# Shorter one-hot row lists, new step numbers, and the value sum between the two score products

## What was changed

One-hots are 128 columns wide instead of 256 and are kept for all four batches of an expert (`places`, 32 blocks); which half of the list a token is in goes into the other operand (`block_vals`: values times a mask for slots below 128 and one for the rest). The list product takes the one-hot block as its weights and 10 value columns, so that the result has list places on partitions; the copy `keep_list` and the transposes `turn_lists` are gone. The four batches' products of an expert stand in one step, on a bank of the pair rotation. Lists, experts and projections of the next batch have new step numbers; the first expert unit starts at step 60 instead of 49. In a step `sum_values(r - 1)` stands between `scores(r, 0)` and `scores(r, 1)`. The statistics of the second norm are taken in each batch's tail of the first layer, and its four normalized batches have a buffer each.

```diff
-LIST0 = SPLIT + 4
-UNIT0, UNIT_STEPS = LIST0 + 25, 12
+LIST_AT = (42, 60, 78, 106, 130, 144, 176, 202)
+LIST_TURN = (51, 69, 88, 115, 139, 153, 185, 211)
+UNIT0, UNIT_STEPS = 60, 12
+FRONT_AT = (24, 25, 32, 33, 41)
...
-            if slot in (1, 6) and 0 <= r < STEPS:
+            if slot in (1, 7) and 0 <= r < STEPS:
                 clock += BLOCK
...
-            if slot == 7 and 0 <= r - 1 < STEPS:
+            if slot == 6 and 0 <= r - 1 < STEPS:
                 clock += VALUES
...
                 dve.wait_ge(S("slot_part"), 2)
+                V.tensor_scalar(block1[:], slot[:], float(P), None, ALU.is_ge)
+                V.tensor_scalar(block0[:], slot[:], float(P), None, ALU.is_lt).then_inc(S("slot_part"), 1)
+                dve.wait_ge(S("slot_part"), 3)
+                V.scalar_tensor_tensor(slot[:], block1[:], -float(P), slot[:], ALU.mult, ALU.add).then_inc(S("slot_part"), 1)
...
+                for blk, mask in enumerate((block0, block1)):
+                    i = V.tensor_tensor(block_vals[:, :, :, :, blk].rearrange("p b k e c -> p (b k e) c"),
+                                        vals[:].rearrange("p b k e c -> p (b k e) c"),
+                                        over(mask[:].rearrange("p b k e -> p (b k e)"), 2, 5), ALU.mult)
...
-                    i = V.tensor_scalar(places[:, k], iota[:], slot[:, b, k, e:e + 1], None, ALU.is_equal)
+                    i = V.tensor_scalar(places[:, b * NBLK + k], iota[:], slot[:, b, k, e:e + 1], None, ALU.is_equal)
...
-                V.tensor_scalar(vals_e[rows, :], b_[rows, 0:K1], 1.0, None, ALU.mult).then_inc(S("list_kept"), 1)
...
-                    m = M(o[32 * b:32 * b + 8, 0:K1], vals[:, b, k, e, :], places[:, k], start=(k == 0), stop=(k == NBLK - 1),
+                    m = M(ps[:, list_bank[0], 10 * b:10 * b + 10], places[:, b * NBLK + k],
+                          block_vals[:, b, k, e].rearrange("p j c -> p (j c)"), start=(k == 0), stop=(k == NBLK - 1),
...
-                    m = nc.tensor.transpose(o[:, j * P:(j + 1) * P], vals_e[:, j * P:(j + 1) * P], ident[:])
...
+                dve.wait_ge(S("x1_ready"), 2 * b + 3)
+                stats(b)
...
-                    if n and b >= 2:
-                        dve.wait_ge(S(f"xn_stored{b % 2}"), 16)
...
                 if piece == UP:
-                    for q in range(4):
-                        up(u, q)
-                        feed(s, 2 + q)
+                    for q2 in range(2):
+                        up(u, 2 * q2)
+                        up(u, 2 * q2 + 1)
+                        feed(s, 3 + 2 * q2)
+                if 0 <= r - 1 < STEPS:
+                    sum_values(r - 1)
+                feed(s, 6)
                 if 0 <= r < STEPS:
                     scores(r, 1)
-                feed(s, 6)
-                if 0 <= r - 1 < STEPS:
-                    sum_values(r - 1)
                 feed(s, 7)
                 if piece == DOWN:
                     for j in range(4):
                         down(u, j, s)
                         feed(s, 8 + j)
+                if e >= 0:
+                    for b in range(B):
+                        list_rows(e, b, s)
+                        feed(s, 8 + b)
...
-                if part in (1, 5, 9, 13):
-                    list_rows(e, part // 4)
-                if part == 14:
-                    turn_lists(e)
```

More of the change, by code:

```diff
@@ L60, in unit_at, with one_hots_at @@
     return (u, piece) if 0 <= u < UNITS else (-1, -1)
+def one_hots_at(s):
+    for e in range(E):
+        if s in range(LIST_AT[e], LIST_AT[e] + 8, 2):
+            return e, (s - LIST_AT[e]) // 2
+    return -1, -1
 def list_at(s):
-    e, piece = (s - LIST0) // (2 * UNIT_STEPS), (s - LIST0) % (2 * UNIT_STEPS)
-    return (e, piece) if 0 <= e < E else (-1, -1)
+    return LIST_TURN.index(s) if s in LIST_TURN else -1
 def feed_table():
@@ L78, in feed_table @@
         for slot in range(1, SLOTS):
-            if slot in (1, 6) and 0 <= r < STEPS:
+            if slot in (1, 7) and 0 <= r < STEPS:
                 clock += BLOCK
-            if slot in (2, 3, 4, 5) and piece == UP:
-                clock += FOUR
-            if slot == 7 and 0 <= r - 1 < STEPS:
+            if slot in (3, 5) and piece == UP:
+                clock += 2 * FOUR
+            if slot == 6 and 0 <= r - 1 < STEPS:
                 clock += VALUES
-            if slot in (8, 9, 10, 11) and piece == DOWN:
+            if slot in (8, 9, 10, 11) and (piece == DOWN or list_at(s) >= 0):
                 clock += FOUR
@@ L91, in feed_table @@
             clock += FOUR
-        if list_at(s)[1] in (1, 5, 9, 13, 14):
-            clock += FOUR
-        if b < B and s % 64 in (18, 19, 34, 35, 44):
+        if b < B and s % 64 in FRONT_AT:
             clock += 2 * FOUR
@@ L117, in first_pair, with pair_after_scores @@
         piece, b = unit_at(q)[1], q // 64 + 1
-        n += 2 * (0 <= q - LAG < STEPS) + 2 * (piece == UP) + (piece == DOWN) + (piece == TURN)
-        n += b < B and q % 64 in (18, 19, 34, 35, 44)
+        n += 2 * (0 <= q - LAG < STEPS) + 2 * (piece == UP) + (piece == DOWN) + (list_at(q) >= 0) + (piece == TURN)
+        n += b < B and q % 64 in FRONT_AT
         n += q - LAG >= 67 and (q - LAG - 67) % 64 == 0
     return n
+def pair_after_scores(s):
+    return 4 + 2 * ((first_pair(s) + 2 * (s >= LAG)) % 2)
 def mixed_layers(nc, t, out):
@@ L228, in mixed_layers @@
         sin = sb("sin", [P, T])
-        acc_tok = sb("acc_tok", [P, T])
-        acc_bf = sb("acc_bf", [P, T], BF16)
-        silu_bf = sb("silu_bf", [P, T], BF16)
+        places = sb("places", [P, B * NBLK, P], BF16)
         x_rows = [sb(f"x_rows{i}", [P, 4, D]) for i in range(2)]
@@ L258, in mixed_layers @@
         w2 = [sb(f"w2_{i}", [P, HID // P, D]) for i in range(2)]
-        iota = sb("iota", [P, K1], BF16)
+        iota = sb("iota", [P, P], BF16)
         tok_pos = sb("tok_pos", [P, B, NBLK, 2], BF16)
@@ L263, in mixed_layers @@
         prest = sb("prest", [P, B, NBLK, E])
-        vals = sb("vals", [P, B, NBLK, E, 8], BF16)
-        vals_e = sb("vals_e", [P, K1])
+        vals = sb("vals", [P, B, NBLK, E, 5], BF16)
+        block1 = sb("block1", [P, B, NBLK, E], BF16)
+        block0 = sb("block0", [P, B, NBLK, E], BF16)
+        block_vals = sb("block_vals", [P, B, NBLK, E, 2, 5], BF16)
         row_f = sb("row_f", [P, E * 2, B])
@@ L271, in mixed_layers @@
         y_out = [sb(f"y_out{i}", [P, 4, D]) for i in range(2)]
-        places = acc_tok[:].bitcast(BF16).rearrange("p (k c) -> p k c", k=NBLK)
+        acc_tok = places[:, 0:2 * NBLK].bitcast(F32).rearrange("p k c -> p (k c)")
+        acc_bf = places[:, 2 * NBLK:3 * NBLK].rearrange("p k c -> p (k c)")
+        silu_bf = places[:, 3 * NBLK:4 * NBLK].rearrange("p k c -> p (k c)")
+        xn1 = [xn[0][:], xn[1][:]] + [s1[:, i].rearrange("p (k d) -> p k d", k=NBLK) for i in range(2)]
         rot_k = [big[0][:, 2 * i:2 * i + 2].rearrange("p j c -> p (j c)") for i in range(2)]
@@ L352, in _ @@
                 sp.wait_ge(S("xn_ready"), B + b + 1)
-                sp.dma_start(xn_dram[b * T:(b + 1) * T].rearrange("(k p) d -> p k d", p=P), xn[b % 2][:]).then_inc(S(f"xn_stored{b % 2}"), 16)
+                sp.dma_start(xn_dram[b * T:(b + 1) * T].rearrange("(k p) d -> p k d", p=P), xn1[b]).then_inc(S(f"xn_stored{b % 2}"), 16)
             def store_rows(b, i):
@@ L400, in load_acc @@
                 sp.wait_ge(S("acc_bf_ready"), b)
-                sp.dma_start(acc_tok[:].rearrange("p (k d) -> p k d", k=NBLK),
+                sp.dma_start(acc_tok.rearrange("p (k d) -> p k d", k=NBLK),
                              acc_dram[b * T:(b + 1) * T].rearrange("(k p) d -> p k d", p=P)).then_inc(S("acc_loaded"), 16)
@@ L418, in _ @@
                 if G + 1 < GROUPS:
[L419 to L422, removed]
                     load_ops(G + 1)
                 move_tops(G)
+                if G % 4 == 1 and G // 4 + 1 < B:
+                    store_rows(G // 4 + 1, 0)
+                    store_rows(G // 4 + 1, 1)
                 if G >= GROUPS - 3:
@@ L537, in finish @@
                 pool.wait_ge(S("silu_ready"), b + 1)
-                gp.tensor_tensor(s1[:, b], s1[:, b], silu_bf[:], ALU.mult).then_inc(S("sg1_ready"), 1)
+                gp.tensor_tensor(s1[:, b], s1[:, b], silu_bf, ALU.mult).then_inc(S("sg1_ready"), 1)
                 pool.wait_ge(S("sg1_ready"), b + 1)
@@ L560, in _ @@
                 if b < B:
-                    if s % 64 == 20:
+                    if s % 64 == FRONT_AT[1] + 1:
                         front(b, 0)
-                    if s % 64 == 36:
+                    if s % 64 == FRONT_AT[3] + 1:
                         front(b, 1)
-                    if s % 64 == 46:
+                    if s % 64 == FRONT_AT[4] + 2:
                         values(b)
@@ L744, in gates @@
                 act.wait_ge(S("acc_loaded"), 16 * b + 16)
-                A(acc_bf[:], acc_tok[:], ACT.Copy).then_inc(S("acc_bf_ready"), 1)
```

(106 more changed lines are left out.)

3 lines of the change are left out of this document (removed).

## The program it belongs to

```python
xn = _layernorm(x, axis=-1)
attn = softmax(einsum('bhqd,bhkd->bhqk', q, k) * scale)      # 4 x 16 heads, 1024 x 1024
s = einsum('bhqk,bhkd->bhqd', attn, v) @ Wo.T + bo
g_, m = top_k(probs_transposed, k)                           # k = 256 per expert and batch
xin = xb[mb]                                                 # rows gathered by the list m
h = gelu(xin @ w1[e]) @ w2[e]                                # 128 -> 512 -> 128
out = zeros.at[flat_idx].add(g_[..., None] * h)              # rows scattered back
x = x + s * silu(out)
```

## Baseline

| | before |
|---|---|
| median of the runs | 1924.36 us |
| the profiled execution's own time, and its span | 1931.39 us, 1929.2 us |
| busy: PE, DVE, ACT, POOL | 1527.5, 1486.4, 978.4, 628.3 us |
| chain that ended last | PE 46%, DVE 29%, issue 13%, ACT 10% |
| maxima on VectorE, L1137 | 1024 of mean 684 ns; 174.4 us idle before them, 169.3 of it for PE L1575 |
| exponentials on ScalarE, L711 | 512 of mean 1026 ns; 262.1 us idle before them, 260.2 of it for PE L1585 |
| max_scores on TensorE, L1575 | 268.7 us busy; 98.8 us idle before them, 95.3 of it for DVE L1137 |
| value sums on TensorE, L1597 | 286.4 us busy; 8.2 us idle before them |
| stretch 1100 to 1250 us: PE, DVE, ACT busy | 127.40, 117.16, 89.77 us of 150; granted clock 0.97 |
| stretch 1400 to 1550 us: PE, DVE, ACT busy | 132.09, 115.86, 92.39 us of 150; granted clock 0.97 |

### Profiler output for the unedited kernel

One profiled execution on the slowest core, in us unless ns is written; L12 is line 12 of the kernel. 1 busy time (PEld: TensorE's weight loads), 2 busy tenths in 40 slices (PEclk: granted clock), 3 DMA queues, 4 the chain that ended last, 5 costly groups with the idle time before them and its releaser, 6 DMA issues.

```text
span 1929.2 us, 21755 instructions
## 1 busy us (share of the span) xinstructions
PE 1527.5 (79%) x7332; PEld 566.3 (29%) x7336; DVE 1486.4 (77%) x2322; ACT 978.4 (51%) x986; POOL 628.3 (33%) x363
## 2 busy tenths in 40 slices
PE   4877886788779767546678987888888898999886
PEld 4322332233224322331122322332323232332211
DVE  4499769958994997789888877787878787877741
ACT  1444445345425543200346674656665666667677
POOL 0066226604650563210232225153224523221200
PEclk9899999998999899755789998999999999999988
DMA  5044014303420441130021112122111221111101
GB/s 155 1 174 152 22 59 159 132 0 107 155 87 0 154 153 65 37 109 1 18 62 51 33 29 40 32 47 67 38 26 23 65 68 21 36 30 35 18 13 55
DMA packets 65581, 121.99 MB, mean 63 GB/s; under 512 B 9422, under 2 KB 35030, under 8 KB 65366
## 3 DMA queue, kind: packets, MB, share of 16 engines
q1 hardware_dynamic: 52956, 108.32, 17.7%
q0 software_dynamic: 12544, 12.59, 4.1%
HBM read 99.26 MB, written 23.72 MB: 64 GB/s over the span
## 4 chain that ended last, share of the span: by engine, by line
PE 46%; DVE 29%; issue 13%; ACT 10%; SPq 1%; DVEq 0%; DMA 0%; ACTq 0%
DVE top L1137 10%; PE ps L1597 9%; PE ps L1575 7%; ACT big L711 5%; PE ps L1585 4%; DVE acc_tok L1108 3%; PE ps L1646 3%; PE ps L1656 3%; DVE hs L864 3%; PE ps L1313 3%; DVE hc L864 3%; DVE hc L872 3%; PE ps L1303 2%; PE ps L1366 2%; ACT ps L590 2%
## 5 line engine op out<-in xcount | busy, mean ns | idle before, releaser
L1137 DVE TENSOR_REDUCE top<-ps 128x1 f32<-128x512 f32 x1024 | 649.8, 684 | 174.4 <-PE ps L1575 169.3
L711 ACT ACTIVATE big<-ps 128x1024 f32<-128x1024 f32 x512 | 496.0, 1026 | 262.1 <-PE ps L1585 260.2
L1575 PE MATMUL ps<-k_op,q_op 48*128 48x512 bf16 x1024 | 268.7, 413 | 98.8 <-DVE top L1137 95.3
L1597 PE MATMUL ps<-big,v_grp 128*32 128x512 f32 x2048 | 286.4, 632 | 8.2 <-ACT o_T L719 7.4
L1303 PE MATMUL ps<-hc,ident 128*128 128x512 f32 x512 | 248.7, 610 | 0.0
L1585 PE MATMUL ps<-q_op,k_op 51*128 51x512 bf16 x1024 | 205.5, 397 | 48.8 <-ACT big L711 24.9
L529 POOL DMA_INDIRECT acc_dram<-y_out,row x64 | 100.5, 1570 | 414.5 <-DVE y_out L1183 362.3
L590 ACT ACTIVATE ps<-dt_,a_neg 128x1024 f32<-128x1024 f32 x128 | 142.1, 1116 | 142.5 <-DVE hc L864 78.3
L446 POOL TENSOR_TENSOR hs<-xc,dA 128x1024 f32<-128x1024 f32 x64 | 153.5, 2401 | 117.8 <-DVE hc L872 66.1
L1575 PEld LDWEIGHTS ps<-k_op,q_op 48*128 48x128 bf16 x1024 | 64.5, 94 | 416.3 <-DVE top L1137 313.3
L1296 PE MATMUL ps<-bc,pick 96*128 96x512 bf16 x256 | 80.0, 395 | 115.2 <-DVE hc L872 115.2
(11 more groups left out here) (229 smaller groups left out, 1858.5 us busy)
## 6 DMA issues: line engine op xcount, KB each, us to landing
dA<-b_dram SPq DMA_DIRECT2D x128, 512.0 KB, 3.7
q_op<-ops_dram SPq DMA_DIRECT2D x32, 192.0 KB, 3.8
k_op<-ops_dram SPq DMA_DIRECT2D x32, 192.0 KB, 4.7
ops_dram<-qk_parts SPq DMA_DIRECT2D x7, 768.0 KB, 3.6
w<-in_w POOLq DMA_DIRECT2D x16, 256.0 KB, 3.6
ops_dram<-qk_parts SPq DMA_DIRECT2D x7, 512.0 KB, 4.5
x_all<-in_x SPq DMA_DIRECT2D x4, 512.0 KB, 6.4
xn_dram<-xn SPq DMA_DIRECT2D x4, 512.0 KB, 4.4
```

What stands on the lines that cost most here:

```text
L711: A(big[r % 2][:, 2 * pair:2 * pair + 2].rearrange("p j c -> p (j c)"), banks(bank, 2), ACT.Exp, scale=HD ** -0.5).then_inc(S("exp_done"), 1)
L1137: V.tensor_reduce(top2[:, c, h * NBLK + k:h * NBLK + k + 1], b_, AX_X, ALU.max).then_inc(S("top_done"), 1)
L1575: M(bank("top_done", n + 1), q_op[r, o, k * P:(k + 1) * P], k_op[r, o, cols[c]], start=True, stop=True).then_inc(S("s_ps"), 1)
L1597: m = M(ps[32 * j:32 * j + 32, 3, :], v_grp[G % 2][:, k, j, :], big[r % 2][:, j, :], start=(k == 0), stop=(k == NBLK - 1), skip_group_chec ...
```

## A guess before measuring

The prediction took TensorE and VectorE holding each other up in the second layer's pipeline as the bound. From 1924 us it took 38, 8 and 10 and added 32 for the new order: 1900 us, range 1858 to 1950.

## Measured

Run time went up by 3.6%.

The changed kernel takes 1996.8 us (median of 4 runs, 1983.97 to 2002.66) against 1924.15 us for the kernel before: the ratio is 1.0365, with a 95% interval of 1.0313 to 1.0417. It is slower by 3.6%. The profiled execution took 2002.66 us, with a span of 2000.4 us.

What follows compares the result with a forecast made beforehand.

Steps and rivals of the forecast that it cites:

- Row lists: Second layer's pipeline: narrower one-hots and cheaper list products save VectorE and TensorE time, net about 38 us on the path.
- the norm's statistics and store: Second norm: statistics taken earlier and the dropped wait for the store, 5.4 us, together give 8 us.
- The wait of the score products for the weighing: TensorE in the pipeline: the moved value sum fills this wait, 10.3 us per ten expert units, saving 10 us over sixteen.
- A light step becomes about 3.0 us long: Pipeline steps with value sums 2.2 us apart stretch to 1.06 + 0.39 + 0.39 + 1.03 and hand-overs, about 3.0 us.
- the 0.8 us: Most that the new order adds to one pipeline step whose value sums had started 2.2 us apart: 0.8 us or less.
- 107 such steps: Five pipeline steps in twelve, 107 in all, were estimated to have value sums 2.2 us apart and so be lengthened.
- slack: Slack in the hand-shake of the maxima takes half of the added 0.8 us or less per step, leaving 32 us.
- The strongest way to slower: Pipeline: short steps pay about 1.0 us in full (+107), half of VectorE's saving counts (-19, -8, -10): 1994 us; slower 0.30.
- the halving: Pipeline: only half of the 0.8 us or less added per short step was charged, leaving 32 us.

## Review

### Why the prediction was wrong

The change is slower because of the order, and the order costs because it closes a ring. With the value sum put back behind both score pairs, and all else as changed, the kernel took 1883.2 us instead of 1996.8: the order costs 113.6 us. The sum of step r - 1 waits for the second exponential of that step. Standing ahead of the second score pair of step r, on an engine that works in program order, it makes that pair wait too, and with it the next exponential. In the old order the pair went in as soon as the exponential had freed its bank, and the sum ran beside the next exponential. Left in the new place but fed from the step before that, with a third buffer, the sum cost 94.9 us less.

The prediction was 1900 us, 1924 - 38 - 8 - 10 + 32, faster with a chance of 0.64. A light step below is one that took under 2.6 us with the sum behind; step lengths are from one profiled execution of each kernel. Point by point:

- *Row lists, 38 us less on the path, and the norm's statistics and store, 8 us less: 46 us.* Right as a sum, and by luck, since two misses cancel: everything but the order made the kernel 44 us faster (ratio 0.9764 with the sum behind), but the pipeline became only 24 us shorter (971.3 to 947.1) and not 38, and 21 us were won ahead of it (first exponential at 941.5, then at 920.4) and not 8. What was missed there is in the last section. The sizes on the engines were close: all 256 one-hots kept VectorE busy for 84.8 us before and 51.4 after, 33 us less where 37 were forecast; a list product fell from 0.139 to 0.040 us where 0.049 was forecast.
- *The wait of the score products for the weighing, 10 us less.* Right for the old lists: with the order alone changed, on the kernel before, it fell from 16.8 to 4.8 us. Not in the changed kernel: with its lists and step numbers and the old order the wait was 4.6 us already, so the new order could hide no more than that. The lists and step numbers had taken the rest, and it is part of the 44 us.
- *A light step becomes about 3.0 us long.* Right: the 95 shortest steps take 2.99 us on average in the changed kernel. With the sum behind they take 1.92 us, and not the 2.2 us that the 0.8 us of the next point start from.
- *107 such steps, and slack takes half of the 0.8 us or less each, so 32 us.* This is the step that failed, in the number of steps and in the slack. Half of 0.8 us for 107 steps is 43 us and not 32; the 32 rest on the "or less". Light steps were counted from a short stretch of the trace; with the sum behind, 146 of 255 steps are under 2.6 us, and in the kernel before it was 134 already. The 146 grow from 302.9 to 446.5 us, 0.98 us each and 143.6 us together. The longer steps gave back 30.6 us (644.2 to 613.7), about a fifth of that and not half. A likely reason is that the maxima that TensorE feeds in between are dealt out by a table fixed when the program is built, so a stretched step does not take in more of them; VectorE sat idle longer before the maxima (198.1 us with the sum behind, 287.5 in the changed kernel). 143.6 - 30.6 is the 113 us, where 32 - 10 = 22 were forecast. The cost of one light step was judged well as long as TensorE's clock stayed at the higher level: 124 of the 146 grew by 0.72 us each, 89.8 us in all. The other 22, which lay wholly or partly at the lower level in the changed kernel, grew by 53.8 us, and for that the prediction had no term.
- *The strongest way to slower: the light steps pay about 1.0 us in full, which ends at 1994 us.* That is nearly what came, 1996.8 us, but its nearness is luck: more steps paid, 30.6 us came back, and 44 us of savings counted, not 37. It still was the better forecast, since the halving had no row behind it.

The two parts do not simply add. The same order on the kernel before, with its old lists, cost 80.0 us and not 113.6. There 134 steps are under 2.6 us and grow by 113.2 us, and the others give back 36.4 us. Of the 134, 118 stayed wholly at the higher clock and grew by 0.71 us each, 84.0 us, nearly the 89.8 us of the changed kernel; the other 16 grew by 29.1 us, against 53.8 us. So the few more short steps are the smaller part of the difference, and the steps at the lower clock the larger.

TensorE's clock goes with a good part of it. In the changed kernel's pipeline the records of the granted clock show 194.1 us at the lower of its two levels, 1.2 GHz; with the sum behind it is 118.1 us. In the kernel before it is 89.8 us, with the order alone changed 130.7 us. Most of what the order added in the changed kernel lies in its light steps: 75.4 us of them are at the lower level, against 8.1 us with the sum behind. Over the last thirty steps, where TensorE idles 0.9 us in each turn of the ring and for most of which no maxima are fed, it is 65.7 of 113.5 us, against 30.8 of 89.4 us. A turn takes 2.51 us at the higher level and 3.59 us at the lower. The Trainium skill, page "TensorE: Matmul & The Clock Gate", section "Part 1: The HAM clock gate", says that the throttled clock is the default and activity releases it. These traces agree, since each kernel with the gaps has more time at 1.2 GHz than the one without them.

How much of the 113.6 us is the clock's stays open, as no run took the clock away by itself. An estimate: had the 22 light steps at the lower level grown by 0.72 us each like the others, they would have added 16 us and not 53.8, so about 38 us of their growth go with the lower level. The clock's own part of that is likely less, because some of these steps hold other waits too: one took 11.62 us with an 8.4 us wait for a load of keys, which with the sum behind falls into the next step, a long one. Of the changed kernel's four runs the one with a mean granted clock of 0.915 took 1983.97 us, and the three with 0.900 or 0.901 took 1996.28 to 2002.66 us, which points the same way.

### What to carry to other kernels

Before moving an instruction ahead of another on an engine that works in order, write down what it waits for and what its new successor feeds: if the two close a loop over another engine, the loop's length is a floor for every step. Then count from the trace how many steps are shorter than that floor, over the whole stage and not in one window, and charge them in full unless a row shows slack: here four fifths of the growth stayed, where the other work of the steps is dealt out beforehand. Look also at what the new gaps do to TensorE's clock: a turn of this loop was 43% longer at the lower level. If the new place is wanted, give the moved work older data, at the price of one more buffer.

### What the runs showed of the hardware that I had not expected

Some of VectorE's elementwise operations on SBUF took several times as long while GpSimd worked on its own tiles. In the kernel before, six of the last eight normalizations ran beside GpSimd's rotary products; timeline of the kernel before (the first line is eight of the same operations without GpSimd work beside them):

```profile
804.79 2.14 DVE L830 TENSOR_SCALAR xn<-x_all,mv,rstd 128x128 f32<-128x128 f32 x8 [5.39 <-DMA xn_dram<-xn]
807.86 12.03 DVE L830 TENSOR_SCALAR xn<-x_all,mv,rstd 128x128 f32<-128x128 f32 x8 [0.93 <-PE ps L1272]
808.24 2.42 POOL L467 TENSOR_TENSOR rot<-rot,cos 128x1024 f32<-128x1024 f32 x1 [62.21 <-ACT rot L696]
```

Eight took 2.14 us alone. Of the last eight, the first two started before GpSimd's first product and took 0.34 us each, and the other six took 2.37, 2.38, 2.51, 1.18, 2.28 and 1.18 us, so the row is 12.03 us long. GpSimd's six operations beside them took 2.42, 2.34, 2.36, 1.04, 2.12 and 1.04 us. Further on, the same two products of the picking, in the kernel before beside GpSimd's work for the next batch:

```profile
929.46 2.35 POOL L468 TENSOR_TENSOR rot<-rot,sin 128x1024 f32<-128x1024 f32 x1
929.88 2.20 DVE L1073 TENSOR_TENSOR picked<-picked,at_thr 128x256 f32<-128x256 f32 x1
931.88 2.40 POOL L471 TENSOR_TENSOR rot<-rot 128x1024 f32<-128x1024 f32 x1
932.12 2.44 DVE L1075 TENSOR_TENSOR picked<-picked,over_thr 128x256 f32<-128x256 f32 x1
```

and in the kernel after, where that projection has moved to a later step:

```profile
916.46 0.42 DVE L1090 TENSOR_TENSOR picked<-picked,at_thr 128x256 f32<-128x256 f32 x1
916.91 0.42 DVE L1092 TENSOR_TENSOR picked<-picked,over_thr 128x256 f32<-128x256 f32 x1
```

A 0.42 us operation took 2.2 and 2.4 us, about as long as GpSimd's own (2.35 and 2.40 us), each ending 0.3 us after one of them (932.08 and 934.56 us against 931.81 and 934.28). The maxima, which read PSUM, were not slowed: the 15 of the kernel before that ran wholly beside rotary work took 681 ns on average, those without it 684 ns. The Trainium skill, page "SBUF — State Buffer", section "SBUF: two separate sides", says that the two engines share one pair of ports, which VectorE needs for an operation in a two-port mode, or for one with two inputs in SBUF when GpSimd's operation reads SBUF, and that whoever starts first holds it for the whole instruction while the other waits. The lengths above agree; in which mode the normalizations ran no run here shows. These two places, 9.9 us in the normalizations and 3.8 us in the two products, are a good part of the 21 us that the kernel gained ahead of its pipeline. That they lie on the path there was not tested.
